# Two transformer layers on one core: the loads, the preparation and the order of the work rearranged

**Trace summary.** How to read it: one execution, slowest core, us unless ns; L and a number is a source line. 1 busy time by engine, 2 the same in 40 slices (tenths; PEclk the granted TensorE clock), 3 DMA queues, 4 the chain that set the end, 5 groups by cost and what they waited for, 6 DMA issues and landing times.

```text
span 356.8 us, 6234 instructions
## 1 busy us (share of the span) xinstructions
PE 318.0 (89%) x2512; PEld 211.1 (59%) x2512; DVE 177.5 (50%) x323; ACT 125.4 (35%) x257; POOL 80.6 (23%) x117
## 2 busy tenths in 40 slices
PE   4794798999999997888899999769999999999993
PEld 2573466476556764555555785325566687767772
DVE  0573715963677425914688325962631344253331
ACT  1324104136501534263545674033566213131210
POOL 4001282224412311000323200034100024621112
PEclk9999599999999999999999999956999999999999
DMA  7999000000000000000000000011000001100000
GB/s 242 404 405 376 2 0 1 2 0 2 3 0 2 0 2 0 2 2 3 0 31 2 2 3 2 29 29 31 2 0 2 31 11 51 59 29 2 15 16 31
DMA packets 8556, 16.28 MB, mean 46 GB/s; under 512 B 2894, under 2 KB 5584, under 8 KB 8144
## 3 DMA queue, kind: packets, MB, share of 16 engines
q1 hardware_dynamic: 6160, 12.56, 9.4%
q0 software_dynamic: 1216, 2.11, 1.9%
q10 hardware_dynamic: 1152, 1.22, 1.1%
HBM read 14.04 MB, written 2.37 MB: 46 GB/s over the span
## 4 chain that ended last, share of the span: by engine, by line
PE 76%; DVE 7%; DMA 5%; SPq 5%; ACT 4%; issue 2%; POOLq 0%; POOL 0%; DVEq 0%
PE wide L1030 69%; DMA token_ids<-in_token_ids 5%; SPq L495 5%; DVE mx L901 3%; ACT probs L703 3%; PE wide L1061 2%; PE wide L1355 2%; PE wide L1226 1%; DVE mx L896 1%; PE wide L1334 1%; DVE X L865 1%; ACT squares L658 0%; PE wide L1177 0%; DVE home L1014 0%; POOLq L327 0%
## 5 line engine op out<-in xcount | busy, mean ns | idle before, releaser
L703 ACT ACTIVATE probs<-wide 128x1024 f32<-128x1024 f32 x56 | 54.7, 1022 | 30.3 <-PE wide L1030 30.3
L1030 PE MATMUL wide<-w_up,TVL 128*128 x160 | 52.1, 469 | 0.0
L901 DVE TENSOR_REDUCE mx<-wide 128x4 f32<-128x1024 f32 x32 | 37.8, 1218 | 28.3 <-PE wide L1030 28.3
L1030 PE MATMUL wide<-home,near 32*128 32x256 f32 (+2 forms) x528 | 43.4, 394 | 6.9 <-ACT probs L703 2.8
L1030 PE MATMUL wide<-qkv,TVL 128*128 128x256 f32 (+1 forms) x128 | 45.0, 503 | 1.4 <-issue 1.1
L1030 PEld LDWEIGHTS wide<-w_up,TVL 128*128 128x128 f32 x160 | 30.0, 196 | 15.6 <-issue 3.9
L1030 PE MATMUL wide<-near,home 32*128 32x512 f32 (+1 forms) x256 | 32.7, 590 | 5.5 <-ACT probs L703 2.3
L1030 PEld LDWEIGHTS wide<-home,near 32*128 32x128 f32 (+1 forms) x528 | 25.0, 194 | 20.7 <-issue 8.5
L896 DVE TENSOR_REDUCE mx<-wide 128x4 f32<-128x1024 f32 (+1 forms) x24 | 28.6, 1219 | 13.8 <-PE wide L1030 13.5
L1030 PEld LDWEIGHTS wide<-qkv,TVL 128*128 128x128 f32 x128 | 24.5, 196 | 17.8 <-issue 16.0
L601 POOL TENSOR_SCALAR_AFFINE_SELECT probs<-probs 128x512 f32<-128x512 f32 (+1 forms) x24 | 19.0, 803 | 61.1 <-ACT probs L703 61.1
(11 more groups left out here) (136 smaller groups left out, 437.9 us busy)
## 6 DMA issues: line engine op xcount, KB each, us to landing
w_up<-in_up SPq DMA_DIRECT2D x2, 1380.0 KB, 14.1
near<-in_near SPq DMA_DIRECT2D x4, 384.0 KB, 9.5
qkv<-in_qkv SPq DMA_DIRECT2D x2, 768.0 KB, 12.2
w_down<-in_down SPq DMA_DIRECT2D x1, 1536.0 KB, 19.1
X<-in_x SPq DMA_DIRECT2D x4, 256.0 KB, 13.8
x_rows<-X SPq DMA_DIRECT2D x4, 256.0 KB, 3.1
memT<-in_memT ACTq DMA_DIRECT2D x4, 128.0 KB, 9.4
norm_w<-in_norm_w SPq DMA_DIRECT2D x1, 512.0 KB, 8.2
```

The source lines that it names most:

```text
L703: act.activation(probs[slot][:], wide[place[scores, b, u // 2][u % 2 * 2] // 2][:], ACT.Exp).then_inc(done[name].sem, 1)
L901: dve.tensor_reduce(mx[:, b, n, 2 * hf:2 * hf + 2, 2 * ip:2 * ip + 2], wide[place["p1c", b, u // 2][u % 2 * 2] // 2][:].rearrange("p (j h ...
L1030: return nc.tensor.matmul(out, lhsT, rhs, start=start, stop=stop, skip_group_check=True, **kw)
```

**Timings so far.**

| | value |
|---|---|
| median time | 357.99 us |
| profiled execution: time, span | 358.5 us, 356.8 us |
| TensorE (PE) busy | 318.0 us, 89% of the span |
| VectorE (DVE) busy | 177.5 us, 50% |
| ScalarE (ACT) busy | 125.4 us, 35% |
| GpSimd (POOL) busy | 80.6 us, 23% |
| granted TensorE clock, mean over the span | 0.966 |
| granted clock from 36 to 45 us, as a share of full speed | 0.50 |
| DMA from 9 to 36 us | 363 to 405 GB/s |
| chain that ended last | PE 76%, DVE 7%, DMA 5%, the queue of SyncE 5%, ACT 4% |

**Task.**

```python
# layer 0: attention to the memory, a gate, a norm
memory_proj = einsum('bme,de->bmd', memory, W_mem)
attn = softmax(einsum('bnd,bmd->bnm', x, memory_proj) / sqrt(D))
memory_context = einsum('bnm,bmd->bnd', attn, memory_proj)
gate = sigmoid(concat([x, memory_context]) @ W_gate.T + b_gate)
x = rmsnorm(x + gate * memory_context, norm_w)
# layer 1: two experts, v and l; a token's expert follows from the mask
vm = (mask[:, :-1] == 1) & (mask[:, 1:] == 1)
n = rmsnorm(x, ln_in_w)
q, k, v = split(where(vm, n @ v_qkv, n @ l_qkv))          # 16 heads
ctx = causal_attention(rotary(q, pos), rotary(k, pos), v)
x = x + where(vm, ctx @ v_dense, ctx @ l_dense)
x = x + cross_attention(rmsnorm(x, ln_post_cross_w) @ cq_w, memory @ ckv_w) @ cdense_w
m = rmsnorm(x, ln_post_attn_w)
mlp_e = (silu(m @ e_gate) * (m @ e_up)) @ e_down           # for e in v, l
x = x + where(vm, mlp_v, mlp_l)
```

**Patch.**

- The loads are issued in another order, some by another engine: mask_rows, the table of the sorting, token_ids and the empty list of rows move from the end of SyncE's queue to ScalarE's; the memory of batches 1 to 3 moves the other way. QKV weights come after all inputs of the first layer.
- Waits are split: `const_loaded` stands for the first part of the constants, `parts_loaded` for the second, `ids_loaded` for token_ids. The rank product no longer waits for token_ids.
- Preparation is split: `masks` becomes `parts`, `ones`, `masks`; `ids` becomes eight pieces of one indirect DMA each. `is_one` is bfloat16.
- TensorE multiplies zeros, 8 times 128 by 512 columns in bfloat16, before its first piece.
- The rank has a number per stage and batch, and one for each preparation; durations in the plan are altered.

```diff
+IDLE = 8
-START = (0.0, 69.6, 52.9, 101.7)
+START = {"first": (-67.0, 35.2, -17.3, 24.6), "qkv": (-82.2, 15.0, 5.3, 138.4), "self": (-25.5, -4.5, -41.8, 74.0), "cross": (-78.5, 26.3, 38.8, 89.9), "mlp": (-77.8, 61.7, 187.9, 130.6)}
+WANTED = {"product": 31.4, "bias": 0, "ones": 90.6, "masks": 25.5, "positions": 166.5, "trig": 0, "parts": 48.6, "experts": 134.0, "rank": 21.6, "ids": 111.0, "rows": 31.6}
-LOADED = {"in": (5.0, 11.0, 13.0, 20.0), "gate": 9.0, "qkv": 18.0, "late": 24.0, "mlp": 36.0}
+LOADED = {"in": (5.0, 8.0, 11.0, 15.0), "x": (10.0, 17.0, 21.0, 22.0), "bias": 8.5, "sorting": 8.5, "mask": 14.0, "gate": 9.0, "qkv": 20.0, "late": 25.0, "mlp": 36.0}
...
-    add("experts", -1, 0, DVE, 0.3, at=30.0)
-    add("rank", -1, 0, PE, 0.6, [("experts", -1, 0)], take=1, at=30.0)
-    add("rank.out", -1, 0, DVE, 1.5, [("rank", -1, 0)], ends=[("rank", -1, 0, 0)], at=30.0)
-    add("ids", -1, 0, POOL, 12.0, [("rank.out", -1, 0)], at=30.0)
-    add("rows", -1, 0, DVE, 0.15, [("ids", -1, 0)])
-    add("masks", -1, 0, DVE, 3.5, at=18.0)
+    add("experts", -1, 0, DVE, 0.5, at=LOADED["sorting"])
+    add("rank", -1, 0, PE, 0.9, [("experts", -1, 0)], take=1)
+    add("rank.out", -1, 0, DVE, 2.4, [("rank", -1, 0)], ends=[("rank", -1, 0, 0)])
+    for i in range(BATCH * NT):
+        add("ids", -1, i, POOL, 1.3, [("rank.out", -1, 0)])
+    add("rows", -1, 0, DVE, 0.3, [("ids", -1, BATCH * NT - 1)], at=40.0)
+    add("ones", -1, 0, DVE, 1.1, at=LOADED["mask"])
+    add("masks", -1, 0, DVE, 1.0, [("ones", -1, 0)])
+    add("parts", -1, 0, DVE, 0.6, at=12.0)
...
-    rank = {key: (START[key[1]] + total - tail[key] if key[1] >= 0 else work[key]["at"]) for key in work}
+    rank = {key: START[work[key]["stage"]][key[1]] + total - tail[key] if key[1] >= 0 else WANTED[key[0].removesuffix(".out")] for key in work}
...
             load(near[0][:, 0:3 * S], t["near"][0], in_loaded[0])
             load(w_gate_mem, t["w_gate"][:, DC:2 * DC], gate_loaded)
+            load(near[1][:, 0:3 * S], t["near"][1], in_loaded[1])
             load(w_gateT[:], t["w_gate"][:, 0:DC], gate_loaded)
             load(w_memT[:], t["w_memT"], gate_loaded)
+            load(memT[:, 1], t["memT"][1], memT_loaded[1])
             load(X[:, 0], t["x"][0], x_loaded[0])
+            load(near[2][:, 0:3 * S], t["near"][2], in_loaded[2])
+            load(memT[:, 2], t["memT"][2], memT_loaded[2])
             load(norm_w[:], t["norm_w"].partition_broadcast(P), norm_loaded)
-            for b in (1, 2):
-                load(near[b][:, 0:3 * S], t["near"][b], in_loaded[b])
+            load(maski, t["mask"].partition_broadcast(P), mask_loaded)
+            load(posi, t["pos"].partition_broadcast(P), pos_loaded)
+            load(near[3][:, 0:3 * S], t["near"][3], in_loaded[3])
+            load(memT[:, 3], t["memT"][3], memT_loaded[3])
+            load(X[:, 1], t["x"][1], x_loaded[1])
             for c in range(DC):
                 load(qkv[:, c], t["qkv"][c], qkv_loaded)
...
             load(w_down[:], t["down"], down_loaded)
-            load(mask_rows[:], t["mask_rows"], mask_rows_loaded)
-            load(by_rank[:], t["sorting"], sorting_loaded)
-            load(token_ids[:], t["token_ids"], sorting_loaded)
-            load(token_at.rearrange("(u p) o -> u (p o)", p=P), t["nowhere"], rows_empty)
...
             load(const[:, 0:C_SEL], t["const"][:, 0:C_SEL], const_loaded)
+            load(mask_rows[:], t["mask_rows"], mask_rows_loaded)
+            load(by_rank[:], t["sorting"], sorting_loaded)
             load(b_gate[:], t["b_gate"].partition_broadcast(P), bias_loaded)
-            load(const[:, C_SEL:], t["const"][:, C_SEL:], const_loaded)
-            for b in range(1, BATCH):
-                load(memT[:, b], t["memT"][b], memT_loaded[b])
+            load(const[:, C_SEL:], t["const"][:, C_SEL:], parts_loaded)
+            load(token_ids[:], t["token_ids"], ids_loaded)
+            load(token_at.rearrange("(u p) o -> u (p o)", p=P), t["nowhere"], rows_empty)
...
+            pe.wait_ge(idle_ready.sem, 1)
+            for _ in range(IDLE):
+                mm(bank(7), idle[:], idle[:].rearrange("p (o k) -> p o k", o=1).to_broadcast([P, 4, P]), True, True)
...
             def rank(_, __):
-                pe.wait_ge(sorting_loaded.sem, 2 * 16)
+                pe.wait_ge(sorting_loaded.sem, 16)
```

More of the change, by code:

```diff
@@ L89 @@
 LANDS = {"gather": 2.5, "ids": 9.0}
-START = (0.0, 69.6, 52.9, 101.7)
+START = {"first": (-67.0, 35.2, -17.3, 24.6), "qkv": (-82.2, 15.0, 5.3, 138.4), "self": (-25.5, -4.5, -41.8, 74.0), "cross": (-78.5, 26.3, 38.8, 89.9), "mlp": (-77.8, 61.7, 187.9, 130.6)}
+WANTED = {"product": 31.4, "bias": 0, "ones": 90.6, "masks": 25.5, "positions": 166.5, "trig": 0, "parts": 48.6, "experts": 134.0, "rank": 21.6, "ids": 111.0, "rows": 31.6}
 PULL = 0.01
 EXPS = ("p2s", "p2c")
-LOADED = {"in": (5.0, 11.0, 13.0, 20.0), "gate": 9.0, "qkv": 18.0, "late": 24.0, "mlp": 36.0}
+LOADED = {"in": (5.0, 8.0, 11.0, 15.0), "x": (10.0, 17.0, 21.0, 22.0), "bias": 8.5, "sorting": 8.5, "mask": 14.0, "gate": 9.0, "qkv": 20.0, "late": 25.0, "mlp": 36.0}
 def plan():
-    work = {}
+    work, stage = {}, [None]
     def add(name, b, j, engine, us, after=(), take=0, quad=False, pair=False, slot=False, ends=(), at=0.0):
@@ L109, in add @@
         work[name, b, j] = dict(engine=engine, us=us, after=[a for a in (*after, last) if a], take=take, quad=quad, pair=pair,
-                                slot=slot, ends=list(ends), at=at)
-    add("experts", -1, 0, DVE, 0.3, at=30.0)
-    add("rank", -1, 0, PE, 0.6, [("experts", -1, 0)], take=1, at=30.0)
-    add("rank.out", -1, 0, DVE, 1.5, [("rank", -1, 0)], ends=[("rank", -1, 0, 0)], at=30.0)
-    add("ids", -1, 0, POOL, 12.0, [("rank.out", -1, 0)], at=30.0)
-    add("rows", -1, 0, DVE, 0.15, [("ids", -1, 0)])
-    add("masks", -1, 0, DVE, 3.5, at=18.0)
-    add("bias", -1, 0, DVE, 2.0, at=7.0)
-    add("positions", -1, 0, DVE, 2.4, at=19.0)
+                                slot=slot, ends=list(ends), at=at, stage=stage[0])
+    add("experts", -1, 0, DVE, 0.5, at=LOADED["sorting"])
[7 more added lines that the diff above has]
+    add("parts", -1, 0, DVE, 0.6, at=12.0)
+    add("bias", -1, 0, DVE, 2.3, at=LOADED["bias"])
+    add("positions", -1, 0, DVE, 2.2, at=LOADED["mask"])
     add("product", -1, 0, PE, 0.9, take=1, at=LOADED["gate"])
@@ L133, in plan @@
         at = LOADED["in"][b]
+        stage[0] = "first"
         one("y", PE, 0.86, take=1, at=at)
@@ L145, in plan @@
         one("gate.tanh", ACTE, 0.6, "gate", ends=["gate"])
-        one("gate.add", DVE, 1.3, "gate.tanh", ends=[("gate", 0, 1)])
+        one("gate.add", DVE, 1.35, "gate.tanh", ends=[("gate", 0, 1)], at=LOADED["x"][b])
         one("square0", ACTE, 0.9, "gate.add")
@@ L154, in plan @@
         one("nT.out", DVE, 1.4, "nT", ("masks", -1, 0), ends=["nT"])
+        stage[0] = "qkv"
         for n in range(NT):
@@ L164, in plan @@
         one("k.out", ACTE, 1.2, "kT", ends=["kT"])
+        stage[0] = "self"
         for u in range(6):
             if u % 2 == 0:
-                one("p1s", PE, (1.9, 1.4, 1.4)[u // 2], "q.out", "k.out", j=u // 2, quad=True)
+                one("p1s", PE, (1.95, 1.55, 1.55)[u // 2], "q.out", "k.out", j=u // 2, quad=True)
             one("maxs", DVE, 1.25, ("p1s", u // 2), j=u, ends=[("p1s", u // 2, u % 2 * 2), ("p1s", u // 2, u % 2 * 2 + 1)])
@@ L173, in plan @@
             if u % 2 == 0:
-                one("p2s", PE, 1.2, "nms.out", "v.out", j=u // 2, quad=True)
+                one("p2s", PE, (1.5, 1.25, 1.25)[u // 2], "nms.out", "v.out", j=u // 2, quad=True)
             one("exps", ACTE, 1.05, ("p2s", u // 2), j=u, slot=True, ends=[("p2s", u // 2, u % 2 * 2), ("p2s", u // 2, u % 2 * 2 + 1)])
@@ L177, in plan @@
         for c in range(2):
-            one("pvs", PE, 1.3, "v.out", ("sels", 0), ("sels", 1), ("sels", 2 + 2 * c), ("sels", 3 + 2 * c), j=c, take=1,
+            one("pvs", PE, 1.45, "v.out", ("sels", 0), ("sels", 1), ("sels", 2 + 2 * c), ("sels", 3 + 2 * c), j=c, take=1,
                 ends=[("exps", u, None) for u in ((2, 3), (0, 1, 4, 5))[c]])
@@ L186, in plan @@
         one("dense.out", DVE, 0.7, "dense", ends=["dense"])
+        stage[0] = "cross"
         one("ckv", PE, 0.86, ("p2s", 2), take=2, at=at)
@@ L194, in plan @@
         one("ciT.out", ACTE, 0.6, "ciT", ends=["ciT"])
-        one("cq", PE, 0.86, "ciT.out", take=1, at=LOADED["late"])
+        one("cq", PE, 0.97, "ciT.out", take=1, at=LOADED["late"])
         one("cq.out", ACTE, 0.38, "cq", ends=["cq"])
@@ L198, in plan @@
             if u % 2 == 0:
-                one("p1c", PE, 1.0, "cq.out", "ck.out", j=u // 2, quad=True)
+                one("p1c", PE, 1.1, "cq.out", "ck.out", j=u // 2, quad=True)
             one("maxc", DVE, 1.25, ("p1c", u // 2), j=u, ends=[("p1c", u // 2, u % 2 * 2), ("p1c", u // 2, u % 2 * 2 + 1)])
@@ L205, in plan @@
             if u % 2 == 0:
-                one("p2c", PE, 1.2, "nmc.out", j=u // 2, quad=True)
```

(54 more changed lines are left out.)

4 lines of the change are left out of this document (removed).

**Predicted.** Loads and each engine's fixed order were taken to bound the kernel where the change acts, TensorE further on. Early terms sum to 11 us, giving 347 us; 4 us for the later order gives 343 us, range 332 to 354.

**Effect.** Change in run time: -4.6%.

The changed kernel takes 338.44 us, the median of four executions (337.1 to 338.93), against 357.16 us before (351.19 to 359.13, now also four). The ratio is 0.954, 95% interval 0.947 to 0.961: faster by some 4.6%, and by 5.2% in the medians. The ratios leave out executions more than 1.5% above a kernel's fastest; the kernel before spreads from 350.9 to 359.3 us, so its ratios compare with its better executions and read smaller than the medians.

A forecast was written before the change was run, and what follows sets the result against it.

The forecast's parts named there:

- the order's term: Later work, where TensorE idles 15.3 us: the new order rearranges everything and is credited 4 us, the least certain term.
- The step that failed: Before the first QKV product: norm1, transposes and masked copies follow batch 0's second rstd at once; QKV 7.0 us earlier.
- The loads' term: Before the first QKV product: with the sorting's inputs loaded first, QKV starts near 34.9 instead of 41.88 us, 7.0 us earlier.
- what is gained early reaches the end: Behind the early part TensorE is busy 148.70 of 164.00 us, so most of the 11 us reaches the end: 347 us.
- The 16 MB: Loads of mask_rows and token_ids stand last in the before's queues, behind 16 MB; VectorE and TensorE idle until they land.
- The clock's term: First batch's QKV product, 12.46 us at granted clock 0.50: without the idle stretch ahead of it, 1.6 us back.
- The 0.5 us for smaller pieces: VectorE's preparation work: splitting it into smaller pieces gives perhaps 0.5 us.
- The zeros' term: TensorE's start: zeros multiplied while waiting for its first load speed the first products; some 2 us return.
- The rival of the prediction: Later work: new places open two stalls, each 5.4 us idle plus about 3 us at half clock; about 364 us; slower 0.08.

**Why the prediction was right in its time and wrong in its reasons.**

The prediction was 343 us in a range of 332 to 354; 338.44 us was measured. It summed 11 us for the early loads, the clock behind them, the zeros and the smaller pieces, and 4 us, called the least certain term, for the order. The runs turn this round. That 343 us came out near is in part luck: the order's term was much too small, and the terms of the loads and the zeros were too large.

**The main cause is the new order of the work, above all the rank per stage and batch.** With all loads of before put back, the changed kernel still took 342.49 us. With exactly the old order (and its places in PSUM) and everything else of the change, it took 355.01 us, against 356.13 us for the kernel before on the same chip. So the order is worth 13.6 us with the old loads (356.13 - 342.49, small pieces and zeros included) and 16.6 us with the new ones (355.01 - 338.44). With only the batches' ranks put back to one number per batch the kernel took 352.48 us, 14 us more than the changed one in the medians and 9 us more at nearly the same granted clock; with only the preparations' ranks put back it took 340.75 us, 2.3 us more, hardly above what the chips differ by.

**The step that failed** was that, with the sorting's inputs loaded first, norm1, the transposes and the masked copies "can follow that rstd at once", so that QKV starts near 34.9 us, 7.0 us earlier. With those loads moved alone, in the kernel before, it started at 39.48 us, 2.4 us earlier, and the kernel took 353.72 us: 3.7 us less in the medians, and a ratio of 1.002 (0.998 to 1.007) that shows no gain. Of the 4.6 us that were missing, 3.5 us had gone before that rstd, which ended at 34.77 instead of 31.27 us: the moved loads stood ahead of b_gate, VectorE began 2.1 us later, and two products of TensorE behind it ran at about half pace. The other 1.1 us lie behind the rstd, 4.7 us to QKV instead of the 3.6 us forecast: VectorE takes its pieces in a fixed order, and the rest of the sorting, 35.77 to 38.18 us, still held the masked copy up by 1.5 us. The prediction put both at nothing: what the loads moved forward push back, and what VectorE still does between the load and QKV. In the changed kernel QKV did start at 33.58 us, near the forecast, but by another way: the first layer of batch 0 ended 3.3 us earlier, that rstd at 27.93 us, and the sorting no longer stood between it and the masked copies. For that it needn't stand behind QKV: with the preparations' ranks put back the rank product came at 22.06 us, and QKV started at 34.37 us.

**The loads' term** was 7.0 of the 11 us. In the new order it measured 4.05 us (342.49 - 338.44) for all loads and 5.2 us for the sorting's four; in the old order, between nothing and 3.7 us for the sorting's four, and 1.1 us for everything but the order, with a ratio of 0.999 (0.992 to 1.005). Loads and order are worth more together (17.7 us, 356.13 - 338.44) than apart (13.6 and 1.1 us). That what is gained early reaches the end was right for the new order: in the traced executions old loads shift the first QKV product, the first gather and the end by the same 5.4 to 5.6 us. The wait behind this was for the input of batch 1, not for the sorting's inputs. The 16 MB that the prediction put in front of the sorting's loads are what DMA moves in the whole execution (16.28 MB); SyncE's queue moves 12.56 MB of them.

The Trainium skill's page "DMA: Bandwidth & Descriptors", section "Queues, rings and completion order", says that the queues of SyncE and ScalarE are separate rows, each taken in its own order and served in turn by the DMA engines. The traces agree: mask_rows, 8 KB, landed 18.5 us after its issue at the end of SyncE's queue, and 5.8 us after it as the fourth load of ScalarE's. No run puts it early in SyncE's queue, so the place in the queue and the choice of the queue aren't separated.

**The clock's term**, 1.6 us of QKV time back without the idle stretch, was about right in the changed kernel, where all QKV products together took 43.2 instead of 45.0 us; with the sorting's loads moved alone they took 44.8 us. The 0.5 us for smaller pieces no run separates.

**The zeros' term**, some 2 us, was wrong: without them the kernel took 337.66 us. They shortened the second product from 2.04 to 1.10 us, but it began at 7.34 us either way, behind ScalarE's copy, and the time was lost again in waits before QKV. The Trainium skill's page "TensorE: Matmul & The Clock Gate", section "What's actually happening", says that the throttled state is the default and activity releases it; the shorter products agree, the kernel's time doesn't move.

**The order's term**, 4 us, was mis-sized: it measured 13.6 us with the old loads and 16.6 us with the new ones. The prediction credited 4 of the 15.3 us that TensorE idled from 80 to 244 us, and that idle time did fall by 3.9 us, to 11.4 us (164.00 - 152.58); but it passed over the second stretch near half clock. In the kernels traced with one number per batch, in the old order or planned again, the clock fell somewhere between 228 and 257 us; with a rank per stage and batch, the loads of before and the rest of the change, TensorE passed 335 matmuls at clock 1.00 in 220 to 260 us, with the old order 253 at 0.83. In the old order TensorE has almost only cross-attention left there and waits for VectorE's maxima. In the new order some QKV products start as late as 176 us (before: 132.5 us at the latest) and the first gather of the MLP starts at 206 instead of 231 us, so that TensorE has other work there. That this is why the stretch is gone is argued from those starts, and no run holds back one batch alone. Waits by themselves don't decide it: the changed kernel has waits of 1.57 and 1.52 us in 200 to 220 us, and its clock is 1.00 there.

**Clock and waits.** That stretch isn't all of it. Executions of the kernel before with a mean granted clock of 0.989 to 0.996 took 350.9 to 353.9 us, those at 0.964 to 0.966 took 357.4 to 359.3 us; the changed kernel at 0.987 to 0.997 took 337.1 to 338.9 us. So some 6 us of the difference go with the clock, and some 13 us remain at nearly the same clock. Three executions at one clock divide the rest: 350.87 us before (0.989), 342.49 us with the new order and the old loads (0.988), 338.63 us with both new (0.988). That is 8.4 us for the order and 3.9 us for the loads. With the new loads the order is worth some 12 us there: the old order took 350.72 us at 0.984, the changed kernel 338.93 us at 0.987. All this rests on single executions. Where those us lie stage by stage isn't shown, since none of the high-clock executions of before was traced.

The rival of the prediction, new stalls behind the change that bring 364 us, didn't come with the ranks chosen; with both tables of ranks old and the new pieces the time did come, 365.47 us, and its trace has one wait of 15.68 us of VectorE for the list of rows, with TensorE idle for 5.20 us behind it. How much of the 365.47 us that wait costs no run separates.

**What to carry to other kernels.**

When engines take their work in a fixed order, don't credit the removal of a wait with the distance to the next wanted piece: list what each engine still has to do in between, in its own order, and look at which loads the moved one pushes back. Here moving the loads alone gave 2.4 of the 7 us at QKV: 3.5 us were lost because another load came later, and the rest because the sorting stood in VectorE's order. Test an order by crossing it with the rest of the change: the old order with the new loads, and the new order with the old loads, told in two runs what no single part could. A stretch where one engine does many short waits in a row is worth looking at for its clock as well as for its idle time; keeping work of another batch back for it is what the new order did here, though no run shows that alone to be the remedy.

**What the hardware showed that was not expected.**

The time of one and the same kernel went with its granted clock from execution to execution: the kernel before took 350.87 us at 0.989 and 359.32 us at 0.966. The clock fell behind a row of short waits, without a long one: in the run with the old ranks of the batches it was down after waits of 1.12, 0.50 and 0.79 us, and the same eight products went from 1.14 to 2.09 us, the lower of the two levels (1.2 GHz). Waits of 1.57 and 1.52 us in the changed kernel, with more work between them, left it at 1.00. Shorter first products, bought with 3.6 us of zeros, were worth nothing measurable (338.44 us with them, 337.66 us without), while half clock in the middle came with TensorE's waits for VectorE.
